# Layer 2 of the first gating cycle in three passes of split operands

### What is the reference?

```python
def _coupling_net(h, w1, b1, w2, b2, w3, b3, w4, b4):
    h = _gelu(h @ w1 + b1)      # 512 -> 512
    h = _gelu(h @ w2 + b2)      # 512 -> 256
    h = _gelu(h @ w3 + b3)      # 256 -> 128
    return jax.nn.sigmoid(h @ w4 + b4)
...
gf = _global_net(x.mean(axis=1, keepdims=True), ...)
out = x
for _ in range(3):
    tf = _coupling_net(out, ...)
    combined = 0.7 * gf + 0.3 * tf
    coupling = 0.1 + adaptive_range * (combined - 0.5) * 2.0
    out = out + coupling * _twist(out)
```

### What was edited?

In the first cycle (`n < SPLIT`, with `SPLIT = 1`) layer 2 is computed by `three_pass` on `w2_hi`, `w2_lo`, `u_hi`, `u_lo`. ScalarE writes each Gelu twice, once rounded to f32r (`u_hi`) and once in f32 (`u`); VectorE subtracts, in place, to `u_lo`. The weight is split again in each batch. `u_hi` of half 0 lies in the second tile of x rows and `u_hi` of half 1 in the high part of transposed x of half 0; the split weight lies in the low part of the same. Therefore the loads of the next batch into these places wait for layer 2 of the first cycle.

```diff
+    SPLIT = 1
+        u_hi_at = [sb.offset, SB_K0]
         x_rows = [staged("f_x_rows0", [P, TT, E]), sb("f_x_rows1", [P, TT, E])]
+        u_hi = [nc.alloc_sbuf_tensor_at(f"f_u_hi{j}", [P, ET, CH], F32R, offset=u_hi_at[j]) for j in range(NJ)]
+        w2_hi = nc.alloc_sbuf_tensor_at("f_w2_hi", [P, ET, F2], F32R, offset=SB_K0 + 8192)
+        w2_lo = nc.alloc_sbuf_tensor_at("f_w2_lo", [P, ET, F2], F32R, offset=SB_K0 + 12288)
...
+        u_lo = [nc.alloc_sbuf_tensor_at(f"f_u_lo{j}", [P, ET, CH], F32R, offset=u_at[j]) for j in range(NJ)]
# sync, loads of x rows
                     for j in range(NJ):
-                        if not first:
-                            sp.wait_ge(x1_ready, TT * (NJ * b + j + 1))
+                        if j == 1:
+                            sp.wait_ge(z2_ready, 2 * turn(b, SPLIT - 1, 0) + 2)
+                        elif not first:
+                            sp.wait_ge(x1_ready, TT * (NJ * b + 1))
                         load_x(b + 1, j)
# gpsimd, loads of the attention's output
-            def load_attention(b, j):
-
-                wait(pool, product_ready, 4 * ET * (NJ * (b - 1) + j + 1) if b else 0)
+            def load_attention(b, j, part):
+
+                if j == 0:
+                    pool.wait_ge(z2_ready, 2 * turn(b - 1, SPLIT - 1, 1) + 2)
+                else:
+                    pool.wait_ge(product_ready, 4 * ET * (NJ * (b - 1) + j + 1))
...
-                    load_attention(b + 1, 0)
-                    load_attention(b + 1, 1)
+                    for j in (1, 0):
+                        for part in range(2):
+                            load_attention(b + 1, j, part)
# tensor, layer2
                 for t in tiles:
+                    if n < SPLIT:
+                        pe.wait_ge(w2_lo_ready, b + 1)
+                        pe.wait_ge(u_lo_ready, ET * turn_split(b, n, j) + t + 1)
+                        for m in range(2):
+                            ms = slice(m * P, (m + 1) * P)
+                            last = three_pass(pe, acc[:, 2 * j + m, :], w2_hi[:, t, ms], w2_lo[:, t, ms], u_hi[j][:, t, :], u_lo[j][:, t, :],
+                                              t == 0, t == ET - 1)
+                            if t == ET - 1:
+                                last.then_inc(z2_ready, 1)
+                        continue
# scalar, first_cycle_h1
+                act.activation(u_hi[j][:, m, :], A[j][:, m, :], ACT.Gelu, bias=small.b1[:, m:m + 1])
                 act.activation(u[j][:, m, :], A[j][:, m, :], ACT.Gelu, bias=small.b1[:, m:m + 1]).then_inc(h1_ready, 1)
+
+            def split_w2(b):
+                act.wait_ge(product_ready, 4 * ET * (NJ * b + 1))
+                if b == 0:
+                    act.wait_ge(w_loaded, 32)
+                act.activation(w2_hi[:], w2[:], ACT.Copy).then_inc(w2_hi_ready, 1)
...
                 last.then_inc(g1_ready, 1)
+                split_w2(b)
                 read_own(b, 1, 1)
# vector
+            def split_w2(b):
+                dve.wait_ge(w2_hi_ready, b + 1)
+                dve.tensor_tensor(w2_lo[:], w2[:], w2_hi[:].bitcast(F32), ALU.subtract).then_inc(w2_lo_ready, 1)
+
+            def split_u(b, n, j):
+                for m in range(ET):
+                    dve.wait_ge(h1_ready, ET * turn(b, n, j) + m + 1)
+                    dve.tensor_tensor(u_lo[j][:, m, :], u[j][:, m, :], u_hi[j][:, m, :].bitcast(F32), ALU.subtract).then_inc(u_lo_ready, 1)
...
                 add_shared(b, 1, 0)
+                split_w2(b)
                 add_shared(b, 1, 1)
                 add_shared(b, 1, 2)
+                split_u(b, 0, 0)
                 add_shared(b, 1, 3)
+                split_u(b, 0, 1)
```

More of the change, by code:

```diff
@@ L1032, in ffn_phase @@
         Bt = [sb(f"f_B{j}", [P, ET, CH]) for j in range(NJ)]
+        u_at = [sb.offset + 4 * ET * CH * j for j in range(NJ)]
         u = [sb(f"f_u{j}", [P, ET, CH]) for j in range(NJ)]
+        u_lo = [nc.alloc_sbuf_tensor_at(f"f_u_lo{j}", [P, ET, CH], F32R, offset=u_at[j]) for j in range(NJ)]
         h2 = [sb(f"f_h2_{j}", [P, 2, CH]) for j in range(NJ)]
@@ L1102, in ffn_phase @@
         h1_ready = sem("f_h1_ready")
+        u_lo_ready = sem("f_u_lo_ready")
+        w2_hi_ready = sem("f_w2_hi_ready")
+        w2_lo_ready = sem("f_w2_lo_ready")
         z2_ready = sem("f_z2_ready")
@@ L1125, in turn, with turn_split @@
             return (CYCLES * b + n) * NJ + j
+        def turn_split(b, n, j):
+            return (SPLIT * b + n) * NJ + j
         def coef_steps(b, n, j):
@@ L1180, in _ @@
         def _(pool):
-            def load_attention(b, j):
-                wait(pool, product_ready, 4 * ET * (NJ * (b - 1) + j + 1) if b else 0)
+            def load_attention(b, j, part):
[3 more added lines that the diff above has]
+                    pool.wait_ge(product_ready, 4 * ET * (NJ * (b - 1) + j + 1))
                 pool.wait_ge(weighted.stored, 32 * 2 * GPB * (b + 1))
-                for part, tile in enumerate((X_hi[j], X_lo[j])):
-                    src = weighted.parts[part, :, b * S + j * CH:b * S + (j + 1) * CH].rearrange("(t p) s -> p t s", p=P)
-                    pool.dma_start(tile[:], src).then_inc(X_loaded[j], 16)
+                src = weighted.parts[part, :, b * S + j * CH:b * S + (j + 1) * CH].rearrange("(t p) s -> p t s", p=P)
+                pool.dma_start((X_hi, X_lo)[part][j][:], src).then_inc(X_loaded[j], 16)
             pool.memset(minus_half[:], -0.5).then_inc(filled, 1)
@@ L1424, in h1 @@
                 act.wait_ge(u_ready, ET * k + m + 1)
+                if n < SPLIT:
+                    act.activation(u_hi[j][:, m, :], u[j][:, m, :], ACT.Gelu, bias=small.b1[:, m:m + 1])
                 act.activation(u[j][:, m, :], u[j][:, m, :], ACT.Gelu, bias=small.b1[:, m:m + 1]).then_inc(h1_ready, 1)
@@ L1707, in batch @@
                         mix(b, n + 1, j)
+                        if n + 1 < SPLIT:
+                            split_u(b, n + 1, j)
                     else:
```

### What did one profiled run look like?

How to read it: one execution, slowest core, us unless ns; L and a number is a source line. 1 busy time by engine, 2 the same in 40 slices (tenths; PEclk the granted TensorE clock), 3 DMA queues, 4 the chain that set the end, 5 groups by cost and what they waited for, 6 DMA issues and landing times. The chain is left out here.

```text
span 1786.3 us, 33819 instructions
## 1 busy us (share of the span) xinstructions
PE 1755.9 (98%) x12328; PEld 1280.2 (72%) x12328; DVE 1436.3 (80%) x2518; ACT 1229.3 (69%) x2149; POOL 654.6 (37%) x591
## 2 busy tenths in 40 slices
PE   7999998999999999999999999999999999999997
PEld 6888887777777777777777777777784674774853
DVE  5544545999999999999999999999675966857848
ACT  3232224999999999999999999999754454445435
POOL 3342342323278552477432785542334020110100
PEclk9999999999999999999999999999999999999999
DMA  7678675766367654477753685644504441330101
GB/s 265 250 247 288 231 262 160 174 167 133 115 171 196 130 140 113 122 214 142 155 143 92 164 200 124 142 96 123 187 12 135 136 117 40 110 95 0 63 1 47
DMA packets 152212, 254.60 MB, mean 143 GB/s; under 512 B 17024, under 2 KB 69504, under 8 KB 152064
## 3 DMA queue, kind: packets, MB, share of 16 engines
q1 hardware_dynamic: 101408, 157.73, 27.4%
q0 software_dynamic: 50080, 93.87, 23.6%
q10 hardware_dynamic: 576, 1.05, 0.2%
HBM read 168.44 MB, written 84.15 MB: 141 GB/s over the span
## 5 line engine op out<-in xcount | busy, mean ns | idle before, releaser
L967 DVE CUSTOM_DVE_ANT_0 a_neg<-a_sc_ps,am 128x1024 f32<-128x1024 f32 x512 | 621.0, 1213 | 1.1 <-PE a_sc_ps L820 1.1
L916 ACT ACTIVATE a_prob<-a_neg,a_row_min 128x1024 f32<-128x1024 f32 x512 | 586.6, 1146 | 7.4 <-DVE a_row_min L967 4.3
L832 PEld LDWEIGHTS a_tr_ps<-ident,a_prob 128*128 128x128 f32 x4096 | 460.6, 140 | 136.1 <-issue 100.3
L832 PE MATMUL a_tr_ps<-ident,a_prob 128*128 128x128 f32 x4096 | 546.0, 276 | 1.4 <-ACT a_probT L896 1.4
L942 DVE COPY a_probT<-a_tr_ps 128x512 f32<-128x512 f32 x512 | 353.8, 691 | 49.0 <-PE a_tr_ps L832 36.5
L896 ACT ACTIVATE a_probT<-a_tr_ps 128x512 f32<-128x512 f32 x512 | 305.6, 597 | 74.2 <-PE a_tr_ps L832 49.0
L1299 PE MATMUL f_acc<-f_u,f_w 128*128 128x512 f32 x384 | 173.2, 595 | 0.0
L716 POOL DMA_DIRECT2D a_q_st<-q_parts x144 | 79.4, 557 | 210.8 <-PE a_sc_ps L820 175.5
L853 PE MATMUL a_o_ps<-a_probT,v_first 128*32 128x256 f32 x2048 | 137.0, 385 | 0.0
L853 PE MATMUL a_o_ps<-a_probT,a_v 128*32 128x256 f32 x2048 | 136.4, 385 | 0.2 <-ACT a_probT L896 0.2
L1299 PEld LDWEIGHTS f_acc<-f_u,f_w 128*128 128x128 f32 x384 | 71.7, 190 | 89.4 <-issue 76.8
(11 more groups left out here) (210 smaller groups left out, 2948.1 us busy)
## 6 DMA issues: line engine op xcount, KB each, us to landing
a_q_st<-q_parts POOLq DMA_DIRECT2D x144, 128.0 KB, 2.9
k_first<-k_parts POOLq DMA_DIRECT2D x24, 512.0 KB, 8.0
a_k_st<-k_parts POOLq DMA_DIRECT2D x24, 512.0 KB, 7.5
a_m_raw<-mask SPq DMA_DIRECT2D x24, 512.0 KB, 4.9
a_adj_raw<-adj SPq DMA_DIRECT2D x24, 512.0 KB, 5.9
p_x_raw<-x POOLq DMA_DIRECT2D x8, 1024.0 KB, 7.7
k_parts<-p_out_hi SPq DMA_DIRECT2D x32, 256.0 KB, 2.8
k_parts<-p_out_lo SPq DMA_DIRECT2D x32, 256.0 KB, 6.0
```

The costliest lines, as they stand in the source:

```text
L832: last = pe.transpose(tr_ps[:, half, j * P:(j + 1) * P], prob[:, r % NPROB, t * P:(t + 1) * P], ident[:])
L916: act.activation(prob[:, r % NPROB, :], neg[:, r % 2, :], ACT.Exp, scale=-1.0, bias=row_min[:, r % 2:r % 2 + 1], accum_out=row_sum[:, r // ...
L967: dve.tensor_tensor_reduce(out=neg[:, r % 2, :], in0=sc_ps[:, r % 2, :], in1=am[:, 2 * qb + qt, :], scale=-1.0, scalar=3.4e38, op0=ALU.add ...
```

### How fast was the old version?

| | |
|---|---|
| time, median of 3 runs | 1787.79 us (1784.71 to 1788.57) |
| profiled execution: its time, its span | 1788.19 us, 1786.3 us |
| mean granted TensorE clock | 0.992 |
| PE busy | 1755.9 us, 98% |
| DVE busy | 1436.3 us, 80% |
| ACT busy | 1229.3 us, 69% |
| POOL busy | 654.6 us, 37% |

### What happened to the run time?

The edit hardly moved the run time (-0.3%).

| | before | after |
|---|---|---|
| time, median of 6 runs each | 1787.62 us (1784.71 to 1790.43) | 1781.51 us (1780.71 to 1782.12) |
| profiled execution: its time, its span | 1788.19 us, 1786.3 us | 1781.25 us, 1779.5 us |
| mean granted TensorE clock | 0.992 | 0.994 |
| PE busy | 1755.9 us | 1744.4 us |
| DVE busy | 1436.3 us | 1467.6 us |

The ratio is 0.997, with a 95% interval from 0.9958 to 0.9981: the changed kernel is faster, by 6.1 us between the medians. The forecast was 1780.5 us, between 1775 and 1786.

What follows compares the result with a forecast made beforehand. The prediction took TensorE to bound the gated network after attention. It summed 1787.8 - 11.5 (products) + 1.5 (Gelu wait) + 2.8 (pair split) = 1780.6 us and predicted 1780.5 us, between 1775 and 1786.

Steps and rivals of the forecast that it cites:

- The products: Layer 2 of the gated network: 64 products, three passes at 0.69 us replacing plain f32 at 0.87, 11.5 us off TensorE.
- The Gelu behind the last product: Before layer 3: the last product, 0.18 us shorter, leaves layer 3 waiting for the Gelu, eight turns, 1.5 us back.
- The pair split: Ahead of ScalarE's split of the pair sums: extra Gelus make a new wait of 0.7 us a batch, 2.8 us.
- VectorE's added work, and the gain on the path: VectorE's 7 us more per batch fall where it waits for TensorE; all 11.5 us saved lie on the end-setting path.
- The strongest way to the other side: Second-half transposes and first network reads held up, some 3.5 us a batch, 14 in all: 1791 us; slower had 0.07.

### Why was the prediction right in its time, and where its steps missed?

The main cause: the kernel is 6.1 us faster because TensorE bounds the gated network and each of 64 products of layer 2 in the first cycle takes 0.68 us in three passes where it took 0.86 in plain f32, 11.4 us in all; more than half of that is given back in four places. With the three passes kept and the split of u left out (one Gelu a tile, no subtraction, the high part read in place of the low) the kernel took 1777.5 us, 10.5 under the kernel before; with the split work kept and the products plain again it took 1791.4 us, 3.4 above it. Neither alone explains the result. Together they give -10.5 + 3.4 = -7.1 us, against -6.1 measured. By the lengths of the network it is -8.2 + 2.2 = -6.0 against -5.2, and 0.6 of these 0.8 us lie in the first batch, where the two do not simply add.

Point by point:

- **The products.** Forecast: 64 x 0.18 = 11.5 us. Measured: 0.858 - 0.680 = 0.178 us a product, 11.4 us. This step was right. The 0.87 and 0.69 us from which it came were both some 0.01 us too long, so that the difference was good by luck: the 0.87 was read in front of layer 3 and holds a part of a wait.
- **The Gelu behind the last product.** Forecast: what the last product saves is lost again to the wait of layer 3, 0.18 us in each of eight turns, 1.5 us. Measured: that wait rose from 0.08 to 0.26 us, 1.4 us in all. Layer 3 starts 0.74 us after the Gelu starts, before and after. With one Gelu a tile the time stood unchanged (5.80 against 5.81 us for a turn's layer 2), and with plain products it was the old one (7.03 us). This step was right. Another 0.1 us a batch, 0.4 us in all, which the forecast did not have, lies in passes behind f32 work, which follow each other at up to 0.24 us in place of 0.227.
- **The pair split** (ScalarE makes the high and GpSimd the low part of the pair sums that layer 1 reads). Forecast: one Gelu, 0.7 us, a batch, 2.8 us. Measured: 0.34 us in three batches and 0.9 in the first, 1.9 us. The mechanism was right and the size too large: in the later batches ScalarE had 0.24 us of idle time ahead of the split, which took up a part of the 0.61 us that a Gelu adds. (That GpSimd ended just in time was not quite so either: TensorE waited 0.3 us for it in the kernel before.) With the two second Gelus moved behind the split the wait fell from 1.9 to 0.3 us.
- **VectorE's added work, and the gain on the path.** Forecast: VectorE's 7 us a batch fall where it waits for TensorE and cost nothing, and all of the products' gain is on the path. This step held in three batches and failed in the first, where it left out 2.6 us. There GpSimd still prepares the last pieces of the attention's output, and four subtractions of VectorE took 6.10 us in place of 2.48. The last adds of layer 1 ended late, and layer 3 waited 2.0 us. From layer 2 to the next batch the first batch took 60.1 us, against 59.9 and 60.1 in two traces of the kernel before, where the second went from 59.7 to 57.3. The subtractions are only a part of it. With no split of u at all the first batch took 59.0 us, so some 1.1 of the 2.6 us went with that work; the other 1.6 us stayed, and 1.2 us of waits are named there: for Gelus of the second cycle, behind VectorE's mix (its recombination of the two products of layer 1, which the kernel before has too), which took up to 1.75 us an operation in place of 0.68 beside GpSimd. With one of GpSimd's pieces held back the four subtractions took 2.49 us and the wait of 2.0 us vanished, but the pieces met VectorE later and the batch took 60.15 us. That the two engines slow each other is shown; which order of their work would bring the first batch its 2.4 us is open.

The sum by the traces: -11.4 + 1.4 + 0.4 + 1.9 + 2.6 = -5.1 us, beside 5.2 us found in the lengths of the network without its low-clock stretches (3.4 us at 1.2 GHz, 1.6 us each). The forecast of 7.2 us came so near to the 6.1 us of the medians partly by luck: 3.0 us of costs were left out (first batch and late passes), 0.9 us too much stood at the pair split, and some 1 us more is, by an estimate from the granted clocks, fewer low-clock stretches in the executions of the changed kernel. The strongest way to the other side, some 14 us of waiting, did not happen: the transposes were held up by nothing that the waits name beyond the 2.0 us that stood there before.

The first profile of each kernel alone would have misled by 1.6 us: the kernel before had two stretches of 3.4 us at 1.2 GHz in its network and the changed one had one. In a second profile of each it was one and two.

The Trainium skill, page "SBUF — State Buffer", section "Who interferes with whom", states that a VectorE instruction with two SBUF inputs contends with a GpSimd instruction that reads SBUF, and that one with at most one SBUF input outside the 2-port modes does not. The trace agrees: the subtractions (two SBUF inputs) went from 0.62 to 1.5 us each beside GpSimd, and the adds with one operand in PSUM stayed at 0.68 us beside it.

### What carries over to other kernels?

When TensorE is the bound, price a cheaper product by the distance of starts of its kind, read where nothing waits behind it. Then look at what the last product in front of each dependent matmul was covering: where that matmul already waits for a Gelu, what the last product saves is lost in full. Added work on a side engine is free only where its neighbours are free too: look at what stands right behind it in that engine's order, and, for VectorE operations with both operands in SBUF, at what GpSimd does at that time, in each batch and not in a typical one. A shorter stage also moves the old work of the side engines against each other, so that even a gain without added work may not come through. Put the half of a split that nobody waits for behind the work that somebody does.

### What did the runs show of the hardware?

- Four 128x512 VectorE operations with both inputs in SBUF took 2.48 us alone and 6.10 or 5.76 us beside GpSimd's tensor operations, whose own 128x512 operations rose from 1.29 to 1.62 us.
- A 128x512 matmul on f32r operands was issued every 0.227 us, a full f32 one, as two records, every 0.858 us; so three passes are 21% shorter than one f32 product.
- The granted clock fell to 1.2 GHz for 3.4 us with TensorE busy for 6.89 of the 7 us before, 1.71 us of it with sixteen one-column products. In eight traces the network had none, one or two such stretches, nine in all, eight of them at those one-column products; one in layer 1 was worth 1.6 us, and two executions of one kernel differed in their number.
